# Wide constant products ahead of five TensorE waits, in the filling and emptying iterations of a four-stage pipeline

## Chip, cores and metric

One core of one Trainium2 chip runs the kernel. The metric is the device time of one execution in microseconds; the time before is 972.28 us, the median of three runs (971.81 to 972.34).

## The reference, cut to what matters

The input is 16 sequences of 256 tokens with 128 features, in float32. Four sublayers follow one another, and each is closed by a residual and a layernorm over the features:

```python
x = _layernorm(x + L0_attn(x))   # 16 heads of 8: a recurrent scan over time, gate, layernorm, Wout
x = _layernorm(x + L0_ffn(x))    # 128 -> 32 -> 512, gelu, 512 -> 32 -> 128
x = _layernorm(x + L1_attn(x))   # convolution over 4 tokens, silu, gated delta rule, 2 heads of 64
x = _layernorm(x + L1_ffn(x))    # fft, frequency weights, ifft: one 128 x 128 product and a bias
```

The gated delta rule of the third sublayer is computed in chunks of 128 tokens. Each chunk needs the inverse of a lower triangular 128x128 matrix for each head.

## The kernel before

The kernel keeps all data in SBUF and has two parts. The first part, up to about 470 us, is the scan of the first sublayer in chunks of 32 tokens. Its steps go around VectorE, GpSimd and TensorE. The second part, which the change touches, computes the other sublayers for eight pairs of sequences (512 tokens each) as a software pipeline of four stages:

- dense (pair n): layernorm, the feed-forward sublayer, layernorm, the input projection and the convolution;
- entry (pair e, one iteration later): the projections for keys, queries, values and gates, the decay scans, the Gram products;
- inverse (pair l, one later again): the triangular inverse. VectorE inverts the 16x16 blocks on the diagonal (`base_inverse`, L834), which come and go through DRAM by DMA, and TensorE merges them in three levels (`a_times_t`, `t_times_m`, `turn_t`, L1437 to L1468);
- rest (pair r, three later): the recurrence between the two chunks of a sequence, the output of the delta rule, layernorm, the last sublayer, layernorm, and the store.

There are eleven iterations. `run` (L393) writes out iterations 0 to 2 and 7 to 10 and loops over the four between them. Where n is an integer, the iteration is one of those written out. In iteration 0 only dense is live, in iteration 1 dense and entry. In iteration 9 inverse and rest are live, in iteration 10 rest alone. No planner orders the work: each engine has its own program, `body`, in a fixed order written by hand, and semaphores tie them together. An engine takes its instructions in that order, so a wait holds up everything written behind it.

The lines that the change and the prediction's steps touch, all in TensorE's program:

- `mm` (L1198) is a product. In float32 one product becomes two matmul instructions, each with its weight load. `pe.transpose` becomes one instruction for a 128x128 tile.
- `turn(n, s, st, src, dst)` (L1415) waits at L1417 for the four tiles that VectorE's `normalise` (L802, rows of line L805) writes, then transposes them at L1419 into a PSUM bank. GpSimd takes the power -1/2 of the variance for it (L618). ScalarE copies the turned bank to SBUF (L1137, L1176, L1183).
- dense calls `turn` twice, at L1498 and L1606, into bank 1. For n > 0 the first call has a wait of its own ahead of it, L1497, on the last of the three convolution steps (L952) of the pair before.
- rest calls `turn` once in TensorE's program, at L1621, into bank 7. Behind it stand `a_times_t(6)` and the last layer's product (L1635), then its transposes (L1641).
- `u_chunk` (L1475) multiplies the inverse by the right-hand sides. Between the two calls rest waits at L1531 for `rst`, which VectorE copies at L866; L1533 is the product behind that wait, and VectorE's L878 takes it up.
- The output of the delta rule stands at L1573 and L1576, evicted by ScalarE at L1163.
- inverse waits at L1583 for the DMAs that put the inverted blocks into `tt` (SP's L500), then transposes at L1588; ScalarE evicts at L1168.
- `attention_out(n + 1)` (L1425) is twelve instructions into bank 0, `hidden` (L1470) the four wide products of the feed-forward sublayer, L1508 and L1509 the first two products of entry. The first DMAs of the inverse are issued by SP at L505, when VectorE's `weights` (L857) have been written.

Bank 7 is used by rest and by the scan part, bank 1 by dense and by the end of the scan part. C is the table of constants in SBUF, and K("ident") the identity in it.

```python
                if dense:
                    if not isinstance(n, int) or n > 0:
                        pe.wait_ge(G["conv1"], (TAPS - 1) * n)
                    turn(n, 0, 0, x_tok, bank[1])
```

Of the kernel before, what the change touches and what calls it, by code (L numbers as in the profile page):

```python
# [107 lines left out]
def layers_kernel(nc, xT, mats, consts, Wf1, Wf2, Wg, Wo1, Wo2, U1t, V1, U2t, V2, cols, out):  # L108
    ctx = ExitStack()
    with ctx:  # L110
        def sb(name, shape):
            return ctx.enter_context(nc.sbuf_tensor(name, shape, F32))
# [7 lines left out]
        bank = [ctx.enter_context(nc.psum_tensor(f"bank{i}", [P, 512], F32)) for i in range(8)]  # L120


        C = sb("C", [P, N_CONST, P])
# [21 lines left out]
        def K(name):  # L145
            return C[:, CONST[name], :]
# [9 lines left out]
        def carve(*shape):  # L156
            n = int(np.prod(shape))
            v = work[:, taken[0]:taken[0] + n]
            taken[0] += n
            assert taken[0] <= WORK  # L160
            names = "abcde"[:len(shape)]
            return v if len(shape) == 1 else v.rearrange(
                f"p ({' '.join(names)}) -> p {' '.join(names)}", **dict(zip(names, shape)))
# [61 lines left out]
        x_tok = carve(TILES, P)  # L225
# [39 lines left out]
        y_tok = carve(TILES, P)  # L265
# [120 lines left out]
        PAIRS = NB // PAIR  # L386
# [810 lines left out]
        def _(pe):  # L1197
            def mm(o, w, x, start=True, stop=True):  # L1198
                return pe.matmul(o, w, x, start=start, stop=stop)  # L1199
# [212 lines left out]
            def tile(x, a):  # L1412
                return x[:, a * P:(a + 1) * P]

            def turn(n, s, st, src, dst):  # L1415

                pe.wait_ge(ln_out[st], 2 * TILES * n + TILES * (s + 1) + st)  # L1417
                for a in range(TILES):
                    x = pe.transpose(tile(dst, a), src[:, a, :], K("ident"))  # L1419
                x.then_inc(ln_tr[st], 1)  # L1420

            def solves(g):
                return [(j, g * GS + j) for j in range(GS)]
# [9 lines left out]
            def body(pair, alt, live):  # L1433
                (n, e, l, r), (dense, entry, inverse, rest) = pair, live
                pe_, pl, pr = alt[1:]

                def a_times_t(lev):  # L1437

                    for g in range(GROUPS):
                        if lev == FIRST:  # L1440
                            pe.wait_ge(G["ti0_ready"], GROUPS * l + g + 1)
                        else:
                            pe.wait_ge(G["tt_ready"], (INV - GROUPS) * l + GROUPS * (lev - FIRST - 1) + g + 1)
                        for j, k in solves(g):
                            if lev < LEVELS - 1:
                                x = mm(tile(bank[4 + g], j), ap[pl][:, k, 0, :], ti[:, k, :])
                            else:
                                x = mm(bank[4 + g][HALF:P, j * HALF:(j + 1) * HALF], ap[pl][:, k, 0, HALF:P], ti[:, k, 0:HALF])
                        x.then_inc(G["m1_mm"], 1)
# [45 lines left out]
                if dense:  # L1495
                    if not isinstance(n, int) or n > 0:
                        pe.wait_ge(G["conv1"], (TAPS - 1) * n)  # L1497
                    turn(n, 0, 0, x_tok, bank[1])  # L1498
                if rest:
                    pe.wait_ge(G["ttf"], GROUPS * (r + 1))  # L1500
                    pe.wait_ge(G["bv_ready"], r + 1)
# [19 lines left out]
                if rest:  # L1521

                    pe.wait_ge(G["u_ready"], r * CH + 1)
                    pe.wait_ge(G["nq_ready"], 3 * (r + 1))
                    for b in range(PAIR):
                        for h in range(H1):
                            x = mm(bank[7][h * D1:(h + 1) * D1, b * D1:(b + 1) * D1], kc[pr][:, b, h * D1:(h + 1) * D1],
                                   u[:, H1 * b * CH + h, :])
                    x.then_inc(G["r_mm"], 1)

                    pe.wait_ge(G["rst_ready"], H1 * (r + 1))  # L1531
                    for b in range(PAIR):
                        x = mm(tile(bank[7], b), nkd[pr][:, b, :], rst[:, b, :])  # L1533
                    x.then_inc(G["nr_mm"], 1)
# [45 lines left out]
                    mm(bank[3][:], K("head1"), sa).then_inc(G["ar_mm"], 1)  # L1580
                if inverse:

                    pe.wait_ge(G["tt_in"], 16 * DIAG * (l + 1))  # L1583
                    if not isinstance(l, int) or l > 0:
                        pe.wait_ge(G["ttf"], GROUPS * l)
                    for g in range(GROUPS):
                        for j, k in solves(g):
                            x = pe.transpose(tile(bank[4 + g], j), tt[pl][:, k, :], K("ident"))  # L1588
                        x.then_inc(G["tr_mm"], 1)
                    a_times_t(4)  # L1590
# [12 lines left out]
                if inverse:  # L1603
                    t_times_m(4)
                if dense:
                    turn(n, 1, 0, x_tok, bank[1])  # L1606
                if inverse:
                    turn_t(4)
                    a_times_t(5)
# [8 lines left out]
                if inverse:  # L1618
                    turn_t(5)
                if rest:  # L1620
                    turn(r, 0, 1, y_tok, bank[7])  # L1621
                if entry:
                    pe.wait_ge(G["kq_ready"], 3 * (e + 1))
                    gram(0)
# [13 lines left out]
                if rest:  # L1638
# [3 lines left out]
                    x.then_inc(G["tok4"], 1)  # L1642
            attention_out(0)
            run(pe, body)


# [37 lines left out]
```

## Time and profile before

| | |
|---|---|
| median of the runs shown | 972.28 us (971.81 to 972.34, 3 runs) |
| the profiled execution | 967.8 us |
| its span, first to last instruction | 966.0 us |
| mean granted TensorE clock | 0.895 of 2.4 GHz |
| TensorE busy | 753.9 us (78%) |
| VectorE, ScalarE, GpSimd busy | 625.4, 296.1, 377.5 us |

Times within the profile are microseconds from the first instruction of the profiled execution. PE is TensorE's matmul side, PEld its weight loads, DVE VectorE, ACT ScalarE, POOL GpSimd, SP SyncE. A clock of 1.00 is 2.4 GHz and one of 0.50 is 1.2 GHz; a value between them is the mean of a stretch that has both. In a timeline row the bracket gives how long the engine sat idle just before, and what released it. A group's duration runs from its first start to its last end, so it holds one tail of the last instruction. The first iteration of the second part begins near 480 us, the second near 515; the ninth (index 8) ends near 893, index 9 near 933, and index 10 with the span.

### The profile page before, as it was taken

The numbers are of one execution on the slowest core, as the hardware profiler recorded it, in microseconds if no ns is written. First come the engines' busy times: TensorE is split into PE (matmuls) and PEld (weight loads), VectorE is DVE, ScalarE is ACT, GpSimd is POOL, SyncE is SP. The second block draws the span as 40 slices with busy tenths as digits, with TensorE's granted clock in tenths as the row PEclk, the third lists the DMA queues.
The fourth block names the chain that finished last, engine by engine and source line by source line (L and its number), as shares of the span: only waits on it lengthen the run. The fifth ranks groups of instructions, "written<-read, shape, count | busy, mean of one in ns | idle before, by whom it ended". The sixth has DMA issues, their size and how long they took to land.

```text
span 966.0 us, 11093 instructions
## 1 busy us (share of the span) xinstructions
PE 753.9 (78%) x3700; PEld 499.9 (52%) x3700; DVE 625.4 (65%) x1556; ACT 296.1 (31%) x465; POOL 377.5 (39%) x422
## 2 busy tenths in 40 slices
PE   2687877877787988898557688888899898869574
PEld 2344343434354666567323446575757575747462
DVE  0368787877786667664623666777777787766452
ACT  1542324232333230010324233434343433412110
POOL 0367677666678888775001111112121212111000
PEclk9788899889997999999677789999999999979595
DMA  5111010101010100000000000001010101010100
GB/s 209 11 23 22 1 22 1 22 1 22 1 23 0 22 0 1 1 1 0 1 0 0 2 11 3 11 3 21 2 22 0 22 1 22 2 22 2 22 12 12
DMA packets 62724, 13.82 MB, mean 14 GB/s; under 512 B 52928, under 2 KB 62224, under 8 KB 62416
## 3 DMA queue, kind: packets, MB, share of 16 engines
q1 hardware_dynamic: 62672, 13.18, 6.7%
q8 instruction: 25, 0.41, 0.2%
q14 instruction: 27, 0.22, 0.1%
HBM read 7.93 MB, written 5.24 MB: 14 GB/s over the span
## 4 chain that ended last, share of the span: by engine, by line
PE 32%; issue 23%; DVE 22%; POOL 15%; DMA 3%; ACT 2%; SPq 2%; POOLq 0%; DVEq 0%; ACTq 0%
PE bank L1199 21%; PE bank L1330 5%; POOL Z L576 3%; PE bank L1336 3%; DVE S L746 3%; POOL Z L573 3%; DVE Z L738 2%; DVE work L805 2%; POOL rn L625 2%; POOL rstdF L618 1%; SPq L505 1%; DVE work L844 1%; DVE work L857 1%; DVE work L841 1%; POOL work L523 1%
## 5 line engine op out<-in xcount | busy, mean ns | idle before, releaser
L1199 PE MATMUL bank<-work 128*128 128x128 f32 (+4 forms) x1280 | 151.3, 290 | 53.8 <-DVE work L866 18.7
L1199 PEld LDWEIGHTS bank<-work 128*128 128x128 f32 (+2 forms) x1280 | 126.7, 179 | 94.3 <-issue 21.7
L1199 PE MATMUL bank<-work,C 128*128 128x128 f32 (+5 forms) x448 | 160.4, 470 | 17.3 <-DVE work L886 5.4
L1330 PE MATMUL bank<-Z,C 128*128 128x512 f32 x160 | 98.8, 703 | 46.2 <-POOL Z L573 46.1
L1199 PEld LDWEIGHTS bank<-work,C 128*128 128x128 f32 (+1 forms) x448 | 89.1, 216 | 69.5 <-issue 28.6
L573 POOL TENSOR_TENSOR Z<-S,work 128x576 f32<-128x576 f32 x80 | 102.8, 1286 | 50.0 <-DVE S L746 49.6
L746 DVE TENSOR_REDUCE S<-Z 128x64 f32<-128x320 f32 (+1 forms) x176 | 106.9, 608 | 13.0 <-DVE Z L742 0.5
L618 POOL TENSOR_TENSOR rstdB<-vepsB,halfpow 128x4 f32<-128x4 f32 x16 | 16.1, 1008 | 191.9 <-DVE vepsB L800 191.9
L576 POOL TENSOR_TENSOR Z<-S,work 128x320 f32<-128x320 f32 x96 | 75.4, 785 | 27.1 <-DVE S L746 26.6
L1336 PE MATMUL bank<-Z,C 128*128 128x256 f32 x192 | 67.6, 436 | 21.5 <-POOL Z L576 21.3
L738 DVE TENSOR_TENSOR Z<-bank,work 128x512 f32<-128x512 f32 x80 | 54.9, 686 | 37.5 <-PE bank L1330 35.9
L618 POOL TENSOR_TENSOR rstdF<-vepsF,halfpow 128x4 f32<-128x4 f32 x16 | 16.9, 1054 | 155.2 <-DVE vepsF L800 155.2
L742 DVE TENSOR_TENSOR Z<-bank,work 128x256 f32<-128x256 f32 x96 | 40.5, 422 | 43.2 <-PE bank L1336 42.0
L1199 PE MATMUL bank<-work,w 128*128 128x512 f32 x128 | 64.6, 642 | 3.0 <-ACT work L1125 2.3
L625 POOL TENSOR_TENSOR rn<-n2m,halfpow 128x16 f32<-128x16 f32 x8 | 23.2, 2900 | 94.0 <-DVE n2m L874 94.0
L1330 PEld LDWEIGHTS bank<-Z,C 128*128 128x128 f32 x160 | 26.9, 211 | 54.4 <-POOL Z L573 54.1
L1199 PE MATMUL bank<-W,work 128*128 128x128 f32 (+1 forms) x256 | 52.6, 330 | 1.4 <-ACT work L1143 1.4
L1336 PEld LDWEIGHTS bank<-Z,C 128*128 128x128 f32 x192 | 31.8, 207 | 42.1 <-POOL Z L576 38.8
L1199 PEld LDWEIGHTS bank<-W,work 128*128 128x128 f32 x256 | 44.6, 216 | 6.8 <-ACT work L1143 4.8
L1199 PEld LDWEIGHTS bank<-work,w 128*128 128x128 f32 x128 | 25.2, 207 | 33.2 <-issue 25.2
L841 DVE TENSOR_TENSOR work<-work 64x15 f32<-64x15 f32 (+7 forms) x120 | 23.7, 197 | 25.9 <-DMA work<-blocks 22.3
L586 POOL TENSOR_TENSOR work<-S,work 128x128 f32<-128x128 f32 x96 | 39.4, 410 | 1.1 <-PE bank L1199 1.1
(181 smaller groups left out, 1298.5 us busy)
## 6 DMA issues: line engine op xcount, KB each, us to landing
xtb<-in_xT_dram SPq DMA_DIRECT2D x1, 2048.0 KB
values<-work SPq DMA_DIRECT2D x8, 256.0 KB, 2.3
work<-values SPq DMA_DIRECT2D x32, 64.0 KB, 3.1
out_dram<-work SPq DMA_DIRECT2D x8, 256.0 KB, 2.4
C<-in_consts_dram SPq DMA_DIRECT2D x1, 1536.0 KB
blocks<-work SPq DMA_DIRECT2D x64, 8.0 KB, 1.5
work<-blocks SPq DMA_DIRECT2D x64, 8.0 KB, 1.7
W<-in_mats_dram SPq DMA_DIRECT2D x1, 896.0 KB
```

Source lines behind the costliest of these rows:

```text
L573: pool.tensor_tensor(Z4[h][:], S[h][:].unsqueeze(3).to_broadcast([P, BH, D0, RANK + 1]), A4[p][:, ns, :].unsqueeze(2).to_broadcast([P, BH, ...
L576: pool.tensor_tensor(Z[h][:], S[h][:].unsqueeze(3).to_broadcast([P, BH, D0, 5]), A[p][:, k, bs, :].unsqueeze(2).to_broadcast([P, BH, D0, 5 ...
L586: pool.tensor_tensor(qs[:, blk % 2, t:t + 2, bs, :], S[h][:].unsqueeze(1).to_broadcast([P, 2, BH, D0]), qp[p][:, 2 * k:2 * k + 2, bs].unsq ...
L618: pool.tensor_tensor(rstd[st][:], veps[st][:], halfpow[:, 0:TILES].unsqueeze(2), ALU.pow).then_inc(ln_pow[st], 1)
L625: pool.tensor_tensor(rn[:], n2m[:], halfpow[:], ALU.pow).then_inc(G["rn_ready"], 1)
L738: v.tensor_tensor(z[:, :, :, 0:RANK], bank[h][:].rearrange("p (b v y) -> p b v y", y=RANK, v=D0), B4[p][:, ns, :].unsqueeze(2).to_broadcas ...
L742: v.tensor_tensor(z[:, :, :, 0:4], bank[h][:, 0:4 * BH * D0].rearrange("p (b v y) -> p b v y", y=4, v=D0), B[p][:, k, BH * h:BH * h + BH, ...
L746: v.tensor_reduce(S[h][:], z[:], AX.X, ALU.add).then_inc(s_ready[h], 1)
L841: v.tensor_tensor(prod, diag[:, j:j + 1, j + 1:BASE].to_broadcast([DIAG * SOLVES, j + 1, w]), dinv[:, 0:j + 1, j:j + 1].to_broadcast([DIAG ...
L1199: return pe.matmul(o, w, x, start=start, stop=stop)
L1330: nc.tensor.matmul(bank[h][:].rearrange("p (n y) -> p n y", y=RANK), K("sum8"), Z4[h][:, :, :, 0:RANK].rearrange("p b v y -> p (b v) y"), ...
L1336: nc.tensor.matmul(bank[h][:, 0:4 * BH * D0], K("sum8"), Z[h][:, :, :, 0:4].rearrange("p b v y -> p (b v) y"), start=False, stop=True, ski ...
```

## The change

A new helper, `keep_busy(o, count)`, issues `count` products of the identity with four constant tiles (128x512) into the bank `o`; nothing reads the result. `turn` gets an optional bank and issues two such products ahead of its wait on `normalise`. dense passes bank 7 in iterations 0 and 1 (n <= 1), rest passes bank 1 in iterations 9 and 10 (n > PAIRS = 8). In these last two iterations two products also go ahead of the wait for `rst` and, where inverse is live, ahead of the wait for `tt_in`. The waits, the semaphores and all else stay.

In the order of TensorE's program these are nine places with two products each: 1 and 2 are the two turns of dense in iteration 0, 3 and 4 those in iteration 1; 5 (`rst`), 6 (`tt_in`) and 7 (turn) lie in iteration 9, 8 (`rst`) and 9 (turn) in iteration 10.

```diff
+            def keep_busy(o, count):
+
+                for _ in range(count):
+                    mm(o[:], K("ident"), C[:, 0:4, :])
+
+            def turn(n, s, st, src, dst, spare=None):
+
+                if spare is not None:
+                    keep_busy(spare, 2)
                 pe.wait_ge(ln_out[st], 2 * TILES * n + TILES * (s + 1) + st)
...
+                filling = isinstance(n, int) and n <= 1
+                emptying = isinstance(n, int) and n > PAIRS
...
-                    turn(n, 0, 0, x_tok, bank[1])
+                    turn(n, 0, 0, x_tok, bank[1], bank[7] if filling else None)
...
+                    if emptying:
+                        keep_busy(bank[1], 2)
                     pe.wait_ge(G["rst_ready"], H1 * (r + 1))
...
+                    if emptying:
+                        keep_busy(bank[1], 2)
                     pe.wait_ge(G["tt_in"], 16 * DIAG * (l + 1))
...
-                    turn(n, 1, 0, x_tok, bank[1])
+                    turn(n, 1, 0, x_tok, bank[1], bank[7] if filling else None)
...
-                    turn(r, 0, 1, y_tok, bank[7])
+                    turn(r, 0, 1, y_tok, bank[7], bank[1] if emptying else None)
```

## Rows read from the trace of the kernel before

**Rows 1.** The page's slices: granted TensorE clock in tenths, 40 slices of 24.1 us

```profile
PEclk9788899889997999999677789999999999979595
```

**Rows 2.** Windows, us; columns: length, PE, PEld, DVE, ACT, POOL busy, PEclk, DMA, GB/s

```profile
486.95:493.70 6.75, 5.96 (x10) 2.80 (x11) 0.05 (x1) 3.25 (x4) 0.00 (x0) 0.50 0.00 0
514.30:521.00 6.70, 5.67 (x10) 2.67 (x11) 1.40 (x2) 1.97 (x4) 0.00 (x0) 0.50 0.00 0
538.20:544.90 6.70, 5.99 (x27) 5.23 (x28) 2.41 (x9) 2.39 (x4) 0.00 (x0) 0.50 0.02 4
896.60:916.80 20.20, 9.63 (x44) 7.74 (x45) 8.10 (x37) 2.17 (x4) 0.00 (x0) 0.50 0.11 24
```

**Rows 3.** TensorE's timeline (start, us, line, tile, count [idle before]): groups of 128x512

```profile
516.44 3.78 PE L1199 MATMUL bank<-work,W 128*128 128x512 f32 x4 [0.27 <-DVE work L963]
...
526.65 3.70 PE L1199 MATMUL bank<-work,w 128*128 128x512 f32 x8 [0.78 <-ACT work L1125]
...
561.76 1.98 PE L1199 MATMUL bank<-work,w 128*128 128x512 f32 x4
...
955.17 2.07 PE L1199 MATMUL bank<-work,wt 128*128 128x512 f32 x2 [0.69 <-ACT work L1183]
```

**Rows 4.** TensorE's timeline, first two iterations

```profile
487.06 1.12 PE L1419 MATMUL bank<-C,work 128*128 128x128 f32 x4 [4.11 <-DVE work L805]
488.86 6.12 PE L1199 MATMUL bank<-work,w 128*128 128x512 f32 x8 [0.69 <-ACT work L1137]
...
505.07 1.11 PE L1419 MATMUL bank<-C,work 128*128 128x128 f32 x4 [4.10 <-DVE work L805]
...
515.06 1.12 PE L1419 MATMUL bank<-C,work 128*128 128x128 f32 x4 [4.61 <-DVE work L952]
```

**Rows 5.** The chain that ended last, second iteration (start, us, what)

```profile
516.44 7.73 PE bank L1199 x16
...
540.16 1.12 PE bank L1419 x4
```

**Rows 6.** TensorE's timeline, last two iterations

```profile
902.12 1.23 PE L1199 MATMUL bank<-work 128*128 128x128 f32 x4 [6.34 <-DVE work L866]
...
913.99 1.97 PE L1588 MATMUL bank<-C,work 128*128 128x128 f32 x8 [3.86 <-DMA work<-blocks]
...
928.82 0.66 PE L1419 MATMUL bank<-C,work 128*128 128x128 f32 x4 [0.62 <-DVE work L805]
...
937.96 1.23 PE L1199 MATMUL bank<-work 128*128 128x128 f32 x4 [2.73 <-DVE work L866]
...
953.37 1.11 PE L1419 MATMUL bank<-C,work 128*128 128x128 f32 x4 [4.09 <-DVE work L805]
```

**Rows 7.** TensorE's timeline, two idle gaps of the scan part

```profile
255.59 1.13 PE L1330 MATMUL bank<-Z,C 128*128 128x512 f32 x2 [2.33 <-POOL Z L573]
...
266.72 1.13 PE L1330 MATMUL bank<-Z,C 128*128 128x512 f32 x2 [2.01 <-POOL Z L573]
```

**Rows 8.** Windows behind these two gaps

```profile
255.59:258.00 2.41, 1.37 (x5) 0.61 (x5) 1.22 (x2) 1.72 (x3) 2.41 (x3) 1.00 0.00 0
258.40:261.60 3.20, 3.20 (x7) 1.50 (x6) 2.75 (x3) 0.00 (x0) 3.20 (x4) 0.50 0.00 0
266.72:275.00 8.28, 6.70 (x25) 4.28 (x26) 7.85 (x12) 0.66 (x3) 7.48 (x6) 1.00 0.00 0
```

**Rows 9.** TensorE's timeline: work of places 6 and 8, here and at other times

```profile
869.17 2.10 PE L1199 MATMUL bank<-work 128*64 128x128 f32 x20
...
871.97 1.04 PE L1588 MATMUL bank<-C,work 128*128 128x128 f32 x8
...
893.74 1.10 PE L1199 MATMUL bank<-work 128*128 128x64 f32 x8
...
939.70 1.97 PE L1199 MATMUL bank<-work 128*128 128x64 f32 x8 [0.52 <-DVE work L878]
942.14 3.63 PE L1199 MATMUL bank<-work 128*64 128x128 f32 x20 [0.47 <-ACT work L1130]
```

More of the change, by code:

```diff
@@ L1413, in tile @@
                 return x[:, a * P:(a + 1) * P]
-            def turn(n, s, st, src, dst):
+            def keep_busy(o, count):
[4 more added lines that the diff above has]
+                    keep_busy(spare, 2)
                 pe.wait_ge(ln_out[st], 2 * TILES * n + TILES * (s + 1) + st)
```

## The prediction

> **What bounds the kernel now.** I read the page's clock line first, then the windows, then TensorE's timeline and the chain that ended last. TensorE's clock is at 2.4 GHz nearly everywhere in the middle of the second half, but it sinks around 480 to 575 us and again after 893 us [rows 1]: there the software pipeline fills and empties, and too few of its four stages are live to keep TensorE at work. Inside those parts it stands at exactly 0.50, that is 1.2 GHz, for whole stretches in which TensorE is busy most of the time [rows 2]. So in the first two and the last two iterations two things bound the time: the long single chain through VectorE, GpSimd, ScalarE and the DMAs, on which TensorE waits, and matmuls at half speed when it gets its operands. The change can touch only the second. A move of 0.2% (1.9 us) is about what a measurement of this kernel can tell from no change.
>
> **What is added.** Nothing is removed and no wait or semaphore is added: TensorE alone gets work. One wide product is two matmul instructions of 128x512. Its price comes from differences, which take out the tail of a group: eight such instructions take 3.70 us and four 1.98 at 2.4 GHz, so four (two products, one place) cost 1.72; four take 3.78 and two 2.07 at 1.2 GHz, so four cost 3.42 [rows 3]. The weight loads lie beside the matmuls. The five edited waits are passed nine times: in iterations 0 and 1 two turns each (places 1 to 4), in iterations 9 and 10 the wait for rst twice, the wait for the inverse's DMA once, the last-layer turn twice (places 5 to 9 in program order: rst, DMA, turn, rst, turn). TensorE takes its instructions in order, so where TensorE does not idle for the price, all its later work moves back by the rest.
>
> **The first two iterations.** Place 1 has an idle gap of 4.11 us ahead of the turn, place 2 one of 4.10, both ended by the normalise [rows 4]; even 3.42 is covered. Places 3 and 4 are different. For iteration 1 the wait on the convolution stands before the turn, so the products come behind that wait: the 4.61 us gap there ends with the convolution at 515.06 and hides nothing of them [rows 4]. The second turn of iteration 1 is in the chain at 540.16, and its row on the timeline carries no idle mark [rows 5].
> Gains: at place 1 the turn takes 1.12 us and the eight hidden-layer instructions behind it 6.12 [rows 4], against 0.66 for such a turn [rows 6] and 3.70 [rows 3] at 2.4 GHz, so at most 2.9 and at least 0. The products start at 1.2 GHz there, make unbroken work out of the gap, and as in the other stretches at half clock the level should return while they or the turn run; part of it is lost again in the rest of the gap. I take half: **-1.4**. At place 2 the products run at 2.4 GHz and leave 4.10 - 1.72 = 2.4 us idle. Of five gaps of 2.33 us in the scan part (one shown) every one lost the level, of five of 2.0 us three kept it (one shown) [rows 7]; but after the one shown the level fell only when TensorE had worked 2.4 us again [rows 8]. The bound is 0.45 for the turn, three times that for the twelve instructions of equal width behind it, 1.8 in all. Work at full clock for some 1.2 us before the fall, half of what that row shows since the others fell sooner, does 2.4 us of slow work: **-1.2**.
> Place 3: TensorE stands at 0.50 from 514.3 to 521.0 and is busy throughout after the turn [rows 2]; the chain takes its work from 516.44 [rows 5]. With 3.42 us in front, the turn ends at 515.06 + 3.42 + 1.12 = 519.60, and until 521.0 only 1.40 us of what follows is done, not 4.56. The missing 3.16 us run at 2.4 GHz: **+1.6**. If the level came back no earlier by this work and the rest ran slowly too it would be +3.4; at 2.4 GHz from the start 1.7, less what then runs faster, so perhaps below nothing. Place 4, the same way: 0.50 from 538.2 to 544.9 [rows 2], start 540.16 [rows 5], 4.74 us of work before against 1.32: 3.42 missing, at 2.4 GHz **+1.7**, bounds as at place 3. The VectorE work for the next pair, the gated products and the first DMA of the inverse queue behind these, so I let both through to the end.
>
> **The last two iterations.** Place 5: a gap of 6.34 us [rows 6] covers both prices; VectorE's inversion sets the pace there, and after the products the clock has time to fall: 0. Place 6: 3.86 us until the DMA lands [rows 6], against 3.42; covered by 0.4. TensorE then comes out of work, not out of a pause, so the eight transposes take 1.04 instead of 1.97 us [rows 6, 9]: **-0.9**, between 0 (no rise) and about -1.5 (the matmuls behind them too). Place 7: only 0.62 us of idle ahead of the turn [rows 6], so 1.72 - 0.62 = **+1.1**, straight on the path, since the last pair's turn, products, statistics and copies hang on it. Place 8: 2.73 us of gap [rows 6] shrinks to 1.0, well under the gaps that kept the level [rows 7]. Behind it come the four small products, 1.23 us [rows 6] against a turn-sized 0.66; u_chunk, 1.97 against 1.10; and the twenty products of the output, 3.63 against 2.10 [rows 9]: at most -3.0. Products 64 columns wide did not raise the clock earlier: TensorE's level stayed 0.50 from 896.6 to 916.8 with 9.63 us of work in it [rows 2]. So I take the first two and half of the third: **-2.2**. Place 9: the gap of 4.09 us [rows 6] covers 3.42. Behind it stand a turn (1.11 against 0.66), the wide product of the last layer (2.07 [rows 3] against 1.98 - 0.86 = 1.12), and four transposes like the turn's: at most -1.9, all on the path to the output DMA. ScalarE's evictions break these up, so I take two of three: **-1.4**.
>
> **Sum**: -1.4 - 1.2 + 1.6 + 1.7 + 0 - 0.9 + 1.1 - 2.2 - 1.4 = -2.7 us. The profiled execution took 967.8 us (span 966.0 and 1.8 around it), 4.5 below the median of the runs; the terms are differences, so I carry them over: 972.28 - 2.7 = **969.6 us**. The first two iterations give +0.7, the last two -3.4.
>
> **Rivals.** (a) *The gaps stay too long in the filling iterations.* Places 1 and 2 gain nothing because the level falls in what is left of the gap, as after all five gaps of 2.33 us [rows 7]; 3 and 4 still cost. -2.7 + 2.6 = -0.1: 972.2 us, no change. For it: place 2's remainder of 2.4 us; against: place 1's products run slowly and leave less. Products that run but change no level on balance, or that never reach the chip, land here as well. The Trainium skill ("TensorE: Matmul & The Clock Gate", section "What's actually happening") says that the moment at which the level can change runs free of the kernel's start, so that one kernel shows different counts of slow matmuls from run to run; by that the gains at places 1, 2, 8 and 9 come out whole or not at all in single executions. The trace agrees so far as like gaps ended differently [rows 7]. 0.30.
> (b) *The level holds throughout.* Places 1, 2, 8 and 9 give their full bounds (2.9, 1.8, 3.0, 1.9 in place of 1.4, 1.2, 2.2, 1.4): 3.4 more, -6.1, 966.2 us. For it: place 8's short remainder; against: the 2.33 us gaps. 0.12.
> (c) *Slower: places 3 and 4 pay in full.* The products stand behind the wait they were to fill, and the level comes back no sooner in program order, so each costs 3.4 rather than 1.6 and 1.7, and places 1 and 2 give nothing: -0.1 + 3.5 = +3.4, 975.7 us. It decides once places 3 and 4 cost more than the 4.5 of places 6, 8 and 9 less the 1.1 of place 7. Against it: both stretches at 0.50 ended under steady work [rows 2]. 0.15.
>
> **How the numbers follow.** The forecast, with its own range of 967.4 to 970.4, has 0.43. With (b) faster is 0.55, same 0.30, slower 0.15. The range goes from (b)'s middle, 966.0, to most of (c), 975.0.
>
> **What would show it.** Granted clock in the profile after: right if 486.95 to 493.7 is above 0.50; if the turn at the DMA wait takes about 1.0 us and the products of place 8 about 0.7 and 1.1; if the row of the iteration-1 turn lies 1.7 to 3.4 us behind the end of the convolution; and if the last-layer turn of iteration 9 starts 1.1 us later after its normalise. Wrong if the last iterations' work still runs at 0.50, or if the DMA wait ends before its products do.

## The result, and the profile after

The changed kernel takes 963.3 us (median of 5 runs, 961.85 to 965.97) against 972.28 (5 runs, 971.8 to 973.67): ratio 0.9912, 95% interval 0.9893 to 0.9932, some 9 us or 0.9% faster. The forecast was 2.7 us faster, with a range down to 966.0. The direction came out, the size did not: the gain is three times as large and outside the range. The profiled execution took 963.57 us, with a span of 961.8.

The page's clock line after, which answers to [rows 1]:

```profile
PEclk9988899889997999999788889999999999988798
```

Slices 20 to 23 stand a tenth higher, the 38th at 7 instead of 5 and the last at 8 instead of 5. TensorE's timeline, first two iterations of the kernel after; answers to [rows 3, 4, 5]. The products are the rows with C alone as input; the change moved the turn's line to L1426.

```profile
482.43 0.45 PE L1203 MATMUL bank<-C,work 128*128 128x128 f32 x1 [8.11 <-ACT work L1111]
...
485.01 2.29 PE L1199 MATMUL bank<-C 128*128 128x512 f32 x4
489.33 0.66 PE L1426 MATMUL bank<-C,work 128*128 128x128 f32 x4 [2.03 <-DVE work L805]
490.67 3.98 PE L1199 MATMUL bank<-work,w 128*128 128x512 f32 x8 [0.69 <-ACT work L1137]
...
500.47 1.88 PE L1199 MATMUL bank<-C 128*128 128x512 f32 x4
504.74 0.66 PE L1426 MATMUL bank<-C,work 128*128 128x128 f32 x4 [2.38 <-DVE work L805]
...
513.04 3.71 PE L1199 MATMUL bank<-C 128*128 128x512 f32 x4 [5.45 <-DVE work L952]
516.58 0.60 PE L1426 MATMUL bank<-C,work 128*128 128x128 f32 x4
517.02 1.88 PE L1199 MATMUL bank<-work,W 128*128 128x512 f32 x4
...
538.29 2.95 PE L1199 MATMUL bank<-C 128*128 128x512 f32 x4
541.08 0.60 PE L1426 MATMUL bank<-C,work 128*128 128x128 f32 x4
...
551.07 1.11 PE L1426 MATMUL bank<-C,work 128*128 128x128 f32 x4 [1.08 <-DVE work L952]
```

Windows of the kernel after (columns as in [rows 2]):

```profile
490.70:494.70 4.00, 3.94 (x8) 1.32 (x8) 0.00 (x0) 3.29 (x5) 0.00 (x0) 1.00 0.00 0
504.70:507.60 2.90, 2.85 (x18) 2.02 (x18) 0.84 (x4) 0.60 (x1) 0.00 (x0) 1.00 0.00 0
509.70:516.40 6.70, 3.36 (x4) 1.41 (x5) 3.90 (x8) 0.63 (x1) 0.00 (x0) 0.50 0.00 0
516.60:537.00 20.40, 16.63 (x63) 9.07 (x61) 8.97 (x28) 8.26 (x13) 3.90 (x2) 1.00 0.00 1
537.05:540.40 3.35, 3.02 (x7) 1.91 (x8) 1.86 (x6) 0.96 (x2) 0.00 (x0) 0.50 0.00 0
540.50:550.60 10.10, 6.20 (x40) 3.99 (x38) 6.40 (x21) 3.15 (x4) 2.70 (x3) 1.00 0.00 1
912.60:956.80 44.20, 32.75 (x228) 23.38 (x226) 17.76 (x67) 7.40 (x13) 3.28 (x4) 1.00 0.04 8
```

Place 1: the products run at 1.2 GHz at first and at 2.4 at the end (2.29 us for the four), 2.03 us of idle remain, and the turn takes 0.66 us instead of 1.12. The eight hidden-layer instructions take 3.98 instead of 6.12. Together that is 2.6 us, nearly the whole bound of 2.9. Place 2: 2.38 us of idle remain, and the level holds through the turn and the attention products (1.00 from 504.7 to 507.6), so nearly the whole bound again. Place 3: the products stand behind the convolution, as predicted, take 3.71 us at half clock, and the turn starts 3.5 us behind the end of the convolution. But the level is back at 516.6, right behind them, so the four wide instructions that follow take 1.88 us instead of 3.78. Place 4: 2.95 us, and then 1.00 from 540.5 on, where before it was 0.50 up to 544.9.

The last two iterations of the kernel after; answers to [rows 6, 9]:

```profile
895.38 1.10 PE L1199 MATMUL bank<-work 128*128 128x64 f32 x8
...
911.66 2.30 PE L1199 MATMUL bank<-C 128*128 128x512 f32 x4
916.00 1.09 PE L1601 MATMUL bank<-C,work 128*128 128x128 f32 x8 [2.04 <-DMA work<-blocks]
...
929.00 1.88 PE L1199 MATMUL bank<-C 128*128 128x512 f32 x4
930.72 0.60 PE L1426 MATMUL bank<-C,work 128*128 128x128 f32 x4
...
937.00 1.98 PE L1199 MATMUL bank<-C 128*128 128x512 f32 x4
939.79 0.71 PE L1199 MATMUL bank<-work 128*128 128x128 f32 x4 [0.81 <-DVE work L866]
941.02 1.10 PE L1199 MATMUL bank<-work 128*128 128x64 f32 x8 [0.52 <-DVE work L878]
942.59 2.08 PE L1199 MATMUL bank<-work 128*64 128x128 f32 x20 [0.47 <-ACT work L1130]
...
951.01 0.66 PE L1426 MATMUL bank<-C,work 128*128 128x128 f32 x4 [2.38 <-DVE work L805]
952.35 1.13 PE L1199 MATMUL bank<-work,wt 128*128 128x512 f32 x2 [0.69 <-ACT work L1183]
954.26 0.66 PE L1654 MATMUL bank<-C,work 128*128 128x128 f32 x4 [0.78 <-ACT work L1190]
```

Place 6: the transposes at the DMA wait take 1.09 us instead of 1.97. Place 7: the products fill the time up to 930.72, 1.0 us behind the end of the normalise, and the turn carries no idle mark. Places 8 and 9: the four small products take 0.71 instead of 1.23, the u_chunk 1.10 instead of 1.97, the twenty products 2.08 instead of 3.63, the last wide product 1.13 instead of 2.07, the transposes 0.66. The window from 912.6 to 956.8 stands at 1.00 throughout.

To compare executions that began their second part at different times, I cut each trace at four starts on TensorE: A, the first transposed input of the second part; B, the turn of iteration 2; C, the first u_chunk of iteration 9; D, the last four transposes. Three of the four of the kernel before are these (its C is the 893.74 of [rows 9]):

```profile
480.15 0.45 PE L1203 MATMUL bank<-C,work 128*128 128x128 f32 x1 [8.11 <-ACT work L1111]
...
552.32 1.12 PE L1419 MATMUL bank<-C,work 128*128 128x128 f32 x4 [1.09 <-DVE work L952]
...
958.02 1.12 PE L1641 MATMUL bank<-C,work 128*128 128x128 f32 x4 [0.78 <-ACT work L1190]
```

After, they are 482.43, 551.07, 895.38 and 954.26, all in the fences above. So A to B went from 72.2 to 68.6 us, C to D from 64.3 to 58.9, while B to C, which the change does not touch, went from 341.4 to 344.3. The profiled execution of before was a short one just there: the 17 profiles of the kernel after and of the runs e1 to e16 below have 343.4 to 346.7 in B to C. That is part of why that execution, 967.8 us, lay below its median, and why the spans differ by only 4.2 us. In all the comparisons of this study the kernel before took 965.4 to 974.5 us.

One profile of before is therefore a poor yardstick for single microseconds. Two runs below, e2 and e11, have the program of before up to C, and their profiles show 70.5 us in A to B, where that of before has 72.2, and 416.7 and 416.9 in A to C, where it has 413.6. Against them, A to B of the changed kernel is 1.9 us shorter, not 3.5, and A to C is 3.8 to 3.9 shorter, not 0.6.

### The profile page after: what moved, and what is told of

It reads as the page before. It is cut to its first block, busy times and chain, and to the rows that moved or that the text cites. A ratio compares the mean times of both kernels' runs of the same rounds, so it can differ in the third digit from the quotient of the medians.

```text
span 961.8 us, 11164 instructions
## 1 busy us (share of the span) xinstructions
PE 761.1 (79%) x3736; PEld 498.9 (52%) x3736; DVE 626.1 (65%) x1556; ACT 295.8 (31%) x465; POOL 377.5 (39%) x422
## 4 chain that ended last, share of the span: by engine, by line
PE 32%; issue 23%; DVE 22%; POOL 15%; DMA 3%; ACT 3%; SPq 2%; POOLq 0%; DVEq 0%; ACTq 0%
PE bank L1199 20%; PE bank L1330 5%; POOL Z L576 3%; PE bank L1336 3%; DVE S L746 3%; POOL Z L573 3%; DVE Z L738 2%; DVE work L805 2%; POOL rn L625 2%; POOL rstdF L618 1%; SPq L505 1%; DVE work L844 1%; DVE work L857 1%; DVE work L841 1%; DMA work<-blocks 1%
## 5 line engine op out<-in xcount | busy, mean ns | idle before, releaser
L1199 PE MATMUL bank<-work 128*128 128x128 f32 (+4 forms) x1280 | 148.6, 287 | 49.0 <-DVE work L866 13.2
L1199 PEld LDWEIGHTS bank<-work 128*128 128x128 f32 (+2 forms) x1280 | 124.5, 176 | 90.0 <-issue 20.8
L1199 PE MATMUL bank<-work,w 128*128 128x512 f32 x128 | 62.6, 623 | 3.0 <-ACT work L1125 2.3
L1199 PE MATMUL bank<-W,work 128*128 128x128 f32 (+1 forms) x256 | 49.0, 316 | 1.4 <-ACT work L1143 1.4
L1199 PEld LDWEIGHTS bank<-W,work 128*128 128x128 f32 x256 | 41.5, 202 | 6.8 <-ACT work L1143 4.5
```

## The experiments

Each run is compared with the kernel before on the same chip. "Narrow", "places" and so on refer to the changed kernel; the diffs are against it unless said otherwise. The table gives the median, the ratio to before with its interval, and the differences of the four starts in the one profiled execution.

```
kernel                    median   ratio  interval          A to B  A to C  C to D
before                                                        72.2   413.6    64.3
after                     963.30  0.9912  0.9893-0.9932       68.6   413.0    58.9
e1  places 1-4            967.10  0.9955  0.9937-0.9973       68.6   412.3    64.8
e2  places 5-9            968.61  0.9956  0.9936-0.9976       70.5   416.7    60.8
e3  places 1,2,6,8,9      961.80  0.9907  0.9887-0.9927       66.8   413.5    58.8
e4  all, 4 columns        972.10  1.0017  1.0000-1.0034       73.0   416.7    64.8
e5  places 3,4,7          973.61  1.0027  1.0002-1.0053       74.4   419.4    65.8
e6  e3 + convolution      960.62  0.9893  0.9856-0.9931       66.4   412.3    58.6
e7  e3, three products    960.86  0.9889  0.9852-0.9927       66.3   412.6    57.7
e8  e3, one product       970.68  0.9994  0.9973-1.0014       70.5   416.9    64.2
e9  place 1               965.90  0.9948  0.9929-0.9967       69.5   413.3    64.9
e10 place 2               970.81  0.9991  0.9979-1.0004       69.5   416.0    64.7
e11 places 8,9            967.22  0.9952  0.9933-0.9971       70.5   416.9    59.1
e12 e7 + convolution      960.55  0.9880  0.9859-0.9901       66.8   413.2    57.7
e13 place 2 + iteration 2 969.27  0.9975  0.9961-0.9989       70.0   413.3    64.7
e14 iteration 2           972.07  1.0003  0.9984-1.0023       70.5   416.6    64.9
e15 e12 + iteration 2     960.56  0.9881  0.9859-0.9903       66.8   413.0    57.8
e16 e15 + more gaps       961.50  0.9892  0.9870-0.9915       66.8   413.6    58.1
e17 e12 + iteration 8     958.21  0.9869  0.9847-0.9892       66.8   407.9    57.9
```

**Which half carries the gain, and is it the clock?** Four kernels: the first iterations alone (e1), the last alone (e2), gaps alone (e3), and all nine places with narrow products (e4).

```diff
-                emptying = isinstance(n, int) and n > PAIRS
+                emptying = False
```

> Only places 1 to 4 keep their products. Theory A (the wide products hold TensorE's clock where they stand): the profile after gained 3.5 us between the first attention output of the second part and the start of iteration 2, and lost 2.9 of it in the loop; so 1 to 3.5 us faster than before, with iteration 2 starting some 3.5 us sooner after the first attention output. Theory B (only the last iterations carry the gain, the first pay for places 3 and 4 what 1 and 2 bring): within 1 us of before.

```diff
-                filling = isinstance(n, int) and n <= 1
+                filling = False
```

> Only places 5 to 9 keep their products. Theory A: the last two iterations are 4 to 6 us shorter and the first two as before, so 4 to 6 us faster than before. Theory B: the same kernel time as with all nine places, 9 us faster. Theory C (the added instructions shift the program against the clock's own changes, whatever they do): no shorter last iterations, time within 2 us of before.

```diff
-                filling = isinstance(n, int) and n <= 1
+                filling = isinstance(n, int) and n < 1
...
-                    if emptying:
+                    if emptying and not inverse:
                         keep_busy(bank[1], 2)
                     pe.wait_ge(G["rst_ready"], H1 * (r + 1))
...
-                    turn(r, 0, 1, y_tok, bank[7], bank[1] if emptying else None)
+                    turn(r, 0, 1, y_tok, bank[7], bank[1] if emptying and not inverse else None)
```

> Products only at places 1, 2, 6, 8 and 9, where TensorE idles; none at 3 and 4 (no gap), 5 (nothing to gain) and 7 (gap of 0.62 us). If places 3, 4 and 7 only cost, as the prediction priced them (1.6, 1.7 and 1.1 us), this is 2 to 4 us faster than the changed kernel, some 960 us. If they hold the clock for what follows, it is no faster, 963 us or more.

```diff
-                    mm(o[:], K("ident"), C[:, 0:4, :])
+                    mm(o[:, 0:4], K("ident"), C[:, 0, 0:4])
```

> All nine places with the same count of products and weight loads, but 4 columns wide instead of 512. Theory A: they hold no clock and take almost no time, so the same as before within 1.5 us, and the granted clock of the last iterations is 0.50 as before. Theory C: 6 to 9 us faster, like the changed kernel.

Measured: -0.45% for e1 and -0.44% for e2, which together are the -0.88% of the whole. This is theory A, with more in the first iterations than it said (4.4 us, interval 2.6 to 6.1); theory B falls. The gaps alone are 1.5 us under the changed kernel by the medians, less than the 2 to 4 that the predicted prices of places 3, 4 and 7 ask for. The intervals of the two ratios overlap, so what these places cost in net can't be read from this pair. The narrow products gain nothing, so theory C falls: it is the width of the work, not the added instructions. The timeline of the narrow kernel:

```profile
911.70 0.85 PE L1199 MATMUL bank<-C 128*128 128x4 f32 x4
915.88 1.97 PE L1601 MATMUL bank<-C,work 128*128 128x128 f32 x8 [3.33 <-DMA work<-blocks]
```

They take 0.85 us of the wait and leave TensorE at half clock: the transposes take 1.97 us, as before, and the last turn 1.12.

**The places without a gap, and the number of products.** e5 has products at 3, 4 and 7 alone (n == 1 in `filling`, no products at the waits for rst and the DMA, the last-layer turn only where inverse is live). e6 to e8 start from e3.

> Products only at places 3, 4 and 7, the three without a gap. Theory P (the prediction's prices: 1.6, 1.7 and 1.1 us, paid on the path): 3 to 5 us slower than before. Theory Q (at 3 and 4 the products raise the level that the work behind them needs, which pays them back; in the profile after, place 3 stood 2.6 us late behind its products but had all but 0.2 us back at the hidden layer, place 4 all but 0.1, place 7 kept 0.9): within 1.9 us of before, on the slow side.

```diff
+                    if isinstance(n, int) and n == 1:
+                        keep_busy(bank[7], 2)
                     if not isinstance(n, int) or n > 0:
                         pe.wait_ge(G["conv1"], (TAPS - 1) * n)
```

> As the run with the gaps alone, and at place 3 two products ahead of the wait on the convolution instead of behind it, inside the 4.6 us gap. If a product in the gap keeps the level for iteration 1's first products, whose turn and four wide instructions then run at 1.00, this is 1 to 3 us faster than the gaps alone, some 960 us. If the level is regained in that stretch anyhow, it is the same within 1 us.

e7 and e8 change the count 2 to 3 and to 1 in e3.

> As the run with the gaps alone, with three products at each place instead of two: 2.6 us at 2.4 GHz, 5.1 at 1.2. At 2.4 GHz the gap of 4.1 us left over shrinks from 2.4 to 1.5, under the 2.0 that kept the level three times in five. If losses of the level in the remainder still cost, 1 to 3 us faster than two. If two already hold it, the same at places 1, 2 and 9, and slower by up to 1.3 us where products run at 1.2 GHz into the end of the wait (place 6: 5.1 against 3.9).

> As the run with the gaps alone, with one product at each place: 0.86 us at 2.4 GHz, which leaves 3.2 us of the 4.1. By the gaps of the scan part (2.33 us lost the level five times in five) most of the gain is gone: 2 us faster than before or less. If a part of the fill is enough, the gain falls with the product's length, to half: 4 to 5 us faster than before.

e5 came out 2.6 us slower (0.2 to 5.1), between the theories: places without a gap do cost. The 4.4 us priced lie inside the interval, so the price is not refuted. The timeline of places 3 and 4:

```profile
513.26 3.78 PE L1199 MATMUL bank<-C 128*128 128x512 f32 x4 [4.60 <-DVE work L952]
516.84 1.06 PE L1426 MATMUL bank<-C,work 128*128 128x128 f32 x4
517.69 2.69 PE L1199 MATMUL bank<-work,W 128*128 128x512 f32 x4
...
539.36 3.18 PE L1199 MATMUL bank<-C 128*128 128x512 f32 x4
542.33 1.03 PE L1426 MATMUL bank<-C,work 128*128 128x128 f32 x4
```

At place 3 the granted clock is 0.50 from 513.4 to 519.2 and 1.00 from 519.4, so the level returns within the four instructions behind the turn, which take 2.69 us instead of 3.78. At place 4 it is 0.50 from 540.0 to 543.0 and 1.00 from 543.4. Counted from A the level comes back after some 41 and 65 us, as in the kernel before (40.9 and 64.8). So without the products of places 1 and 2 those of 3 and 4 do not bring the level back sooner, and what is paid back is what the prediction paid back: work that now falls behind that moment.

e6 and e7 are some 1 us under e3 by their medians, not more than the intervals can tell. The products ahead of the convolution did not give e6 what it was built for: its turn takes 1.07 us and the four wide instructions 3.01, and with three products (e12 below) the turn takes 0.66 but the four still 3.37. e8 is the clear one: with one product the whole gain is gone, as the scan's gaps had said, not half.

```profile
481.23 1.79 PE L1199 MATMUL bank<-C 128*128 128x512 f32 x2
485.54 0.66 PE L1426 MATMUL bank<-C,work 128*128 128x128 f32 x4 [2.53 <-DVE work L805]
486.89 6.72 PE L1199 MATMUL bank<-work,w 128*128 128x512 f32 x8 [0.69 <-ACT work L1137]
...
503.69 1.11 PE L1426 MATMUL bank<-C,work 128*128 128x128 f32 x4 [3.24 <-DVE work L805]
```

Its first turn is at 2.4 GHz (0.66 us) but the hidden layer behind it takes 6.72 us, and the second turn 1.12 after a remaining gap of 3.24 us. Behind one product, which leaves 2.53 and 3.24 us, the level is lost. Two products leave 1.66 to 2.04 us at place 1 and 2.38 at place 2, and the level is kept in all five profiles with them at place 1 and in all six at place 2.

At place 9 two products are not always enough. They leave 2.37 to 2.38 us there in four profiles. In those of the kernel after and of e11 everything behind the gap runs at 2.4 GHz; in those of e3 and e6 the level is lost behind it. This is e6:

```profile
945.07 0.66 PE L1426 MATMUL bank<-C,work 128*128 128x128 f32 x4 [2.37 <-DVE work L805]
946.42 2.07 PE L1199 MATMUL bank<-work,wt 128*128 128x512 f32 x2 [0.69 <-ACT work L1183]
```

The wide product takes 2.07 us, as before, instead of 1.13. In e2 the level fell at place 8, within the twenty products (2.83 us). Three products, which leave 1.5 us at place 9, kept the level there in all five profiles that have them (e7, e12, e15 to e17).

**One place at a time.** e9 and e10 have one turn of iteration 0 each, e11 the last iteration (`n > PAIRS + 1`), e12 joins e6 and e7, with two products at places 6 and 8.

> Products at place 1 alone. Theory M (place 1 carries the first iterations' gain): 2.5 us shorter up to the second turn, as in the profile after, so the prediction's -1.4 was half of what it is, and 2 to 4 us faster than before. Theory N (places 1 and 2 need each other): under 1.5 us faster, since the level is lost again in the gap of place 2.

> Products at place 2 alone. Theory M: the prediction's 1.2 us or less, within 1.9 us of before. Theory N: under 1 us. Theory O (the remaining gap of 2.4 us keeps the level, unlike the gaps of 2.33 us in the scan part): 1.7 to 2.5 us faster than before, the turn at 0.66 us.

> Products at places 8 and 9 alone. If these carry the last iterations' gain, as in the profile after (3.6 us by the twelve attention products, 2.4 more behind them, against 2.2 and 1.4 predicted): 5 to 6 us shorter from the u_chunk of iteration 10 to the last transposes, 4 to 6 us faster than before. If the products at 6 are needed to bring the level up before: 2 to 3.5 us.

> Both versions that came out ahead, in one: three products ahead of the turns at places 1, 2 and 9 and ahead of the wait on the convolution, two at places 6 and 8, none at 3, 4, 5 and 7. If the two gains are of different stretches: 1 to 2 us faster than either, 959 us, 13 us under before. If three products already hold the level over to the convolution: as with three alone, 961 us.

Place 1 alone gives 5.1 us (3.2 to 6.9), places 8 and 9 alone 4.7 (2.8 to 6.5), place 2 alone 0.9 (-0.4 to 2.0). Place 1:

```profile
484.33 2.63 PE L1199 MATMUL bank<-C 128*128 128x512 f32 x4
488.64 0.66 PE L1426 MATMUL bank<-C,work 128*128 128x128 f32 x4 [1.68 <-DVE work L805]
489.99 3.98 PE L1199 MATMUL bank<-work,w 128*128 128x512 f32 x8 [0.69 <-ACT work L1137]
...
504.06 1.12 PE L1426 MATMUL bank<-C,work 128*128 128x128 f32 x4 [4.10 <-DVE work L805]
```

The hidden layer runs at 2.4 GHz, and place 2's turn is slow after its full gap of 4.10 us, so place 1 needs no help from place 2: theory M. Place 2 alone:

```profile
503.09 1.88 PE L1199 MATMUL bank<-C 128*128 128x512 f32 x4
507.35 0.66 PE L1426 MATMUL bank<-C,work 128*128 128x128 f32 x4 [2.38 <-DVE work L805]
```

Theory O was right about the level: 2.38 us of gap, and a turn of 0.66. It was wrong about the time: A to B is as short as with place 1, yet A to C stands with the kernels that gain nothing. Place 1 in turn gives more than its own stretch: the turn and the hidden layer save 2.6 us, the time 3.2 to 6.9, and A to C is 3.4 to 3.6 us shorter than in e2 and e11. Where the rest comes from is not shown. e12 is not faster than e7 by more than the intervals can tell.

**Where place 2's gain goes.** In A to B, e10 is 2.7 us shorter than the profile of before, though its time is hardly shorter, and the runs of this part look for what takes this back. Against e2 and e11 it is only 1.0 us shorter, and A to C is 0.7 to 0.8 shorter (416.0 against 416.7 and 416.9), much like the 0.9 of the time. So nothing need be taken back, and 2.7 was mostly the one profile of before.

In the profile of e10 TensorE is at half clock for 10 us near 600 us (granted clock 0.50 from 598.5 to 608.6); in that of e9 it is not (1.00 from 595 to 608). This stretch does not decide the time of C: e3, e7 and e12 have it and reach C early, e4 and e14 do not and reach it late. Two gaps of iteration 2, of 1.33 and 1.54 us, stand ahead of it. e13 adds one product in each to e10, e14 to the kernel before, e15 to e12; e16 adds to e15 three products in the 3.3 us gap of iteration 1 ahead of that Gram product and two in iteration 2 ahead of the wait on `kqt_ready`.

```diff
+                    if isinstance(n, int) and n == 2:
+                        keep_busy(bank[7], 1)
                     pe.wait_ge(G["ap_ready"], SOLVES // 2 * e + 2)
                     gram(1)
...
                 if inverse:
+                    if isinstance(n, int) and n == 2:
+                        keep_busy(bank[7], 1)
                     t_times_m(6)
```

> Place 2 alone shortened the first two iterations by 2.7 us, but the time came out the same; its profile has the level at 0.50 for 10 us near 600 us, behind two gaps of 1.33 and 1.54 us, where the profile of place 1 alone kept 1.00. This adds one product in each of these two gaps of iteration 2 (ahead of the second Gram product and of the last merge). Theory R (the gain is given back there): near 600 us the level stays, and the kernel is 2 to 4 us faster than before. Theory S (place 2 gains nothing that lasts, whatever iteration 2 does): within 1.5 us of before, like place 2 alone.

> Only these two single products in iteration 2, none of the nine places. Theory R: the level at 600 us is what they hold, and the kernel before loses it there only in some executions, so 0 to 2 us faster than before. Theory S: the same within 1 us.

> The version with three products and the convolution, with the two single products of iteration 2. Theory R: 2 to 3.5 us faster than that version, some 957.5 us. Theory S: as that version, 960.5 us.

> As the one before, and three products in the gap of 3.3 us ahead of iteration 1's second Gram product and two in the 2.3 us ahead of the decay products of iteration 2. Theory R, carried on: the stretches at 0.50 near 550 and 570 us go, 2 to 4 us faster than the one before. If the products run at 1.2 GHz there and overrun their gaps: no faster, or up to 2 us slower.

e13 gains 2.4 us over before (1.1 to 3.8), and its A to C falls from 416.0 to 413.3; alone the two products give nothing. So far this is theory R. But e13's interval overlaps that of e10, and e15 and e16, which theory R put 2 to 4 us lower each, did not move. Theory R is not borne out, and what e13 gains over e10 is not settled. Before e17, every profile of a kernel with two or more products at place 1 has A to C at 412.3 to 413.6, and of those without it only e13 and the one execution of before come so low. The others have 416.0 to 416.9, and e5 419.4. Savings of other sizes before the loop do not get through to C. The two groups stand apart early: the transposes of inverse in iteration 3 begin 140.0 to 142.0 us after A in the first (143.9 in the profile of before) and 144.6 to 145.4 in the second.

**Iteration 8.** The two groups suggested a stretch further on that takes savings back. In iteration 8 the level was at 0.50 for over 13 us in e12's profile, the first window below. e17 adds products there, ahead of rst (1), of the right-hand sides (2) and of `kqt_ready` (2):

```diff
+                    if isinstance(n, int) and n == PAIRS:
+                        keep_busy(bank[1], 2)
                     pe.wait_ge(G["rhs_ready"], r + 1)
```

> As the version with three products and the convolution, and in iteration 8, where dense is no longer live, one product ahead of the wait for rst (gap 1.79 us), two ahead of the right-hand sides (2.57) and two ahead of the decay products (2.33). In every profile so far the level was at 0.50 for 13.7 us there, with some 10 us of matmuls behind these gaps. Theory T (the gains of the first iterations stop at this stretch, which holds matmuls at half clock on the path): the stretch is gone, 2 to 4 us faster than that version, some 957.5 us. Theory U (VectorE's inversion and the DMAs bound iteration 8, and the matmuls lie beside them): the stretch is gone or shorter, the time the same within 1 us.

```profile
858.30:871.70 13.40, 10.11 (x40) 7.68 (x42) 8.14 (x28) 0.38 (x1) 2.90 (x1) 0.50 0.08 10
```

```profile
850.00:872.00 22.00, 18.19 (x113) 12.38 (x112) 14.69 (x47) 3.57 (x7) 2.90 (x1) 1.00 0.05 7
```

The stretch is gone and A to C falls to 407.9, the lowest of all and 5.3 us below e12. Not all of this is iteration 8's, since up to there the two kernels have the same program. The transposes of inverse in iterations 7 and 8, first e12, then e17:

```profile
821.91 1.04 PE L1603 MATMUL bank<-C,work 128*128 128x128 f32 x8
...
873.47 1.04 PE L1603 MATMUL bank<-C,work 128*128 128x128 f32 x8
```

```profile
817.40 1.04 PE L1609 MATMUL bank<-C,work 128*128 128x128 f32 x8
...
866.03 1.09 PE L1609 MATMUL bank<-C,work 128*128 128x128 f32 x8 [0.53 <-DMA work<-blocks]
```

From one to the other e12 takes 51.6 us and e17 48.6; all other profiles lie between 50.7 and 51.7. So some 2.9 us are iteration 8's, and matmuls at half clock were on the path there, as theory T says. Some 2.5 us e17 already had in iteration 7 (337.4 against 339.9 us after A), where the edit has not begun: two executions differ by that much. In time it is 2.3 us faster than e12 by the medians and 1.1 by the ratios, the fastest of all at 958.2 us, but the intervals overlap, so the times do not tell theory T from theory U. It is faster than before by 12.7 us (10.5 to 14.9).

## Why the prediction was wrong, by its own steps

- **What bounds, and the mechanism**: right. Width makes the difference (e4), and work at half clock on the path in both pairs of iterations becomes work at full clock.
- **Place 1, -1.4**: the step that failed most, a term sized too small. "I take half" supposed that the level would be lost again in the rest of the gap. It was not, in any of the five profiles with two products there: the hidden layer ran at 2.4 GHz, and of the bound of 2.9 us in its own stretch 2.6 came. In time, place 1 alone brings 5.1 us (3.2 to 6.9). That is more than the bound; where the part beyond it comes from stays open.
- **Place 2, -1.2**: the reasoning from the gaps of 2.33 us failed, since the level holds over 2.38 us in all six profiles with two products there. The size was about right, by luck: in time -0.9, with an interval (-2.0 to 0.4) that takes in both 0 and the -1.2.
- **Places 3 and 4, +1.6 and +1.7**: the products do stand on the path. I let the level come back as before, 40.9 and 64.8 us after A (521.0 and 544.9). That is so in e5, where these products stand without those of places 1 and 2. In the changed kernel it came back 34.2 and 58.1 us after A (516.6 and 540.5), and the price was lower: A to B of e1 and of the changed kernel is 1.8 us above that of e3, against 3.3 priced. With place 7's +1.1 the price was 4.4 us; e5 measured 2.6 (0.2 to 5.1), which doesn't exclude it.
- **Place 5, 0 and place 6, -0.9**: as said; the transposes take 1.09 for 1.97 us. **Place 7, +1.1**: its turn, with 0.62 us of gap before, now waits for the products, about as priced (1.0).
- **Places 8 and 9, -2.2 and -1.4**: too small by the profiles. C to D of e11 is 59.1 us, against 64.7 to 64.9 in e9, e10, e13 and e14, which have no products there: some 5.7 us, against 3.6. In time e11 gives 4.7, but its interval (2.8 to 6.5) takes in the 3.6. In the kernel after and in e11 all of both bounds came; in e2, e3 and e6 a part was lost, as shown above. A term was left out: the twelve products of the attention-like output between the two places run at 2.4 GHz too, and take 1.56 us instead of 2.83.
- **The sum**: place 1 alone (-5.1), place 2 alone (-0.9), places 3, 4 and 7 (+2.6), place 6 (-0.9 as predicted) and places 8 and 9 (-4.7) make -9.0 by the middles of their intervals, near the -8.6 of the ratio. Of the 6 us missing from the forecast, most is place 1, the rest places 8 and 9 and the lower price of 3, 4 and 7.
- **Rivals**: (a) named the right danger, but it comes at places 1 and 2 with one product (e8), not with two; with two it came at place 9 in e3 and e6. (b), the level held throughout, was nearest, with 966.2 us and a chance of 0.12; it kept 1.6 and 1.7 us for places 3 and 4. (c) fell with places 1 and 2, which gave their gains, and with e5, where places 3, 4 and 7 cost 2.6 us (0.2 to 5.1) and not the 7.9 that (c) asks for. The rule of the Trainium skill ("TensorE: Matmul & The Clock Gate", section "What's actually happening") is that the moments at which the level can change run free of the kernel's start. The traces agree so far: before, e2 and e11 have one program up to C and their profiles stand 1.7 us apart at B and 3.3 at C. By that rule I let each gain come whole or not at all. So it was at places 1 and 2, which came whole or nearly so in every profile with two products, but not everywhere: at place 9 of e6 the turn kept the level (0.66 us) and the product behind it did not (2.07).
- **Range**: too narrow below. The middles between the bounds were all taken on one side, and the bounds of places 1, 2, 8 and 9 with places 3 and 4 paid back would have given -9.6 + 1.1 - 0.9 = -9.4 us. That this lies so near the measured time is partly luck, since place 1 gave more than its bound and place 2 less.

## What to carry to other kernels

Where TensorE works in bursts behind gaps of a few microseconds, filler products in the gaps can be worth more than they look: price the fill by the work behind the gap that runs at half clock, and don't discount a bound without a row that shows the loss. A filler that overruns its gap costs less than its length if what follows would have run at half clock. Here one product per gap was lost whole, two held the level in most profiles, and three in all at places 1, 2 and 9. Measure over several executions, and compare profiles with more than one of the kernel before: two executions of the same program stood 3 us apart here.

## What the runs showed that was not expected

The level held over remaining gaps of 2.03 and 2.38 us behind two wide products at places 1 and 2, though five gaps of 2.33 us in the scan part had each lost it, as did the 2.37 us at place 9 in e3 and e6. What parts these cases is not shown. Four narrow matmul instructions, 4 columns wide, took 0.85 us at half clock, so narrow fillers are not free. Executions of one kernel lay up to 9 us apart (965.4 to 974.5 us for the kernel before). And A to C came in two groups 3 us apart, with e5 and e17 outside, not in proportion to what was saved before B; why, stays open.
